# A six-stage Perceiver kernel: the up projection and its weight transposes moved behind the gate projection, more staging slots, padded latent keys, pointer operands in the search

**Profiler page.** The page is one execution under the profiler, slowest core; times in us unless marked ns, Lnnn a source line. Parts: engine busy times, 40 slices in busy tenths (PEclk is TensorE's granted clock), DMA queues, the critical chain, the costliest instruction groups (busy, mean ns, idle before and its releaser), DMA issues.

```text
span 474.4 us, 7454 instructions
## 1 busy us (share of the span) xinstructions
PE 439.1 (93%) x2851; PEld 329.0 (69%) x2851; DVE 215.3 (45%) x564; ACT 173.2 (37%) x515; POOL 77.9 (16%) x89
## 2 busy tenths in 40 slices
PE   5999999999999979999999199999999999999984
PEld 4596796797589566599998046585766866675552
DVE  4213233134132543399999821332535235543555
ACT  4322322232231541547666103337445245441020
POOL 4421021003002100114413201121322013000001
PEclk9999999999999999999999679999999999999997
DMA  8961500920480498031522501991676140040000
GB/s 297 370 240 59 208 1 8 358 80 0 153 291 1 149 346 247 4 93 58 202 68 83 183 1 53 328 373 42 226 263 236 36 171 8 1 178 1 0 1 11
DMA packets 40819, 64.38 MB, mean 136 GB/s; under 512 B 3950, under 2 KB 21518, under 8 KB 40784
## 3 DMA queue, kind: packets, MB, share of 16 engines
q1 hardware_dynamic: 40304, 63.64, 38.5%
q10 hardware_dynamic: 224, 0.23, 0.1%
q0 software_dynamic: 256, 0.04, 0.1%
HBM read 63.77 MB, written 0.13 MB: 135 GB/s over the span
## 4 chain that ended last, share of the span: by engine, by line
PE 70%; DVE 19%; DMA 4%; ACT 2%; issue 2%; SPq 1%; POOL 1%; POOLq 0%; DVEq 0%
PE bankA L534 29%; PE bankTO L713 6%; PE bankW L730 6%; PE bankA L514 5%; PE bankS L684 5%; DVE work L1451 3%; PE bankTO L693 3%; DVE work L1433 3%; DMA wq_sb<-in_L_attn_w_gate 2%; DMA wq_sb<-in_L_xattn_Wq 2%; DVE small L1453 2%; PE bankW L817 2%; PE bankA L630 2%; PE bankA L579 1%; DVE small L1435 1%
## 5 line engine op out<-in xcount | busy, mean ns | idle before, releaser
L534 PE MATMUL bankA<-wv_hi,ctx_hi 128*128 128x256 f32 x256 | 74.7, 292 | 0.0
L534 PE MATMUL bankA<-wv_hi,ctx_lo 128*128 128x256 f32 x256 | 72.4, 283 | 0.0
L534 PE MATMUL bankA<-wv_lo,ctx_hi 128*128 128x256 f32 x256 | 72.4, 283 | 0.0
L534 PEld LDWEIGHTS bankA<-wv_hi,ctx_hi 128*128 128x128 f32 x256 | 49.0, 191 | 3.1 <-issue 2.6
L534 PEld LDWEIGHTS bankA<-wv_lo,ctx_hi 128*128 128x128 f32 x256 | 49.1, 192 | 0.6 <-issue 0.5
L534 PEld LDWEIGHTS bankA<-wv_hi,ctx_lo 128*128 128x128 f32 x256 | 49.0, 192 | 0.0
L1215 DVE COPY kv<-bankA 128x512 f32<-128x512 f32 (+1 forms) x22 | 14.8, 678 | 50.4 <-PE bankA L534 45.6
L534 PE MATMUL bankA<-wk_hi,ctx_hi 128*128 128x256 f32 x128 | 37.1, 290 | 0.0
L534 PE MATMUL bankA<-wk_lo,ctx_hi 128*128 128x256 f32 x128 | 36.2, 283 | 0.0
L534 PE MATMUL bankA<-wk_hi,ctx_lo 128*128 128x256 f32 x128 | 36.2, 283 | 0.0
L1142 POOL TENSOR_TENSOR wk_lo<-wk_in,wk_hi 128x1024 fp32r<-128x1024 f32 x8 | 19.0, 2374 | 104.4 <-ACT wk_hi L950 104.4
(11 more groups left out here) (235 smaller groups left out, 823.1 us busy)
## 6 DMA issues: line engine op xcount, KB each, us to landing
wo_sb<-in_L_xattn_Wo SPq DMA_DIRECT2D x8, 2048.0 KB, 8.8
wq_sb<-in_L_xattn_Wq SPq DMA_DIRECT2D x7, 2048.0 KB, 9.0
wk_in<-in_L_xattn_Wk SPq DMA_DIRECT2D x8, 512.0 KB, 7.3
wv_in<-in_L_xattn_Wv SPq DMA_DIRECT2D x8, 512.0 KB, 8.2
wq_sb<-in_L_ffn_w SPq DMA_DIRECT2D x12, 256.0 KB, 3.4
wq_sb<-in_L_attn_w_gate SPq DMA_DIRECT2D x10, 256.0 KB, 4.6
wq_sb<-in_L_attn_w_up SPq DMA_DIRECT2D x10, 256.0 KB, 5.8
wo_sb<-in_ctx SPq DMA_DIRECT2D x8, 256.0 KB, 4.7
```

What stands on the lines that cost most here:

```text
L534: mm = pe.matmul(dst, st(a, k), mv(b, k), start=(k == 0 and n == 0), stop=(k == KT - 1 and n == 2))
```

**Timings so far.**

| what | us |
|---|---|
| profiled execution, time / span | 476.19 / 474.4 |
| TensorE / VectorE / ScalarE / GpSimd busy | 439.1 / 215.3 / 173.2 / 77.9 |
| gate projection, start | 191.84 |
| up projection (L796 into bankTO), start and length | 196.52, 4.80 |
| first count of the search (L1433), start | 198.19 |
| last matmul of the fill, end | 259.85 |
| end of the last VectorE operation of the search (L1475) | 271.4 |
| L1435 (64 values, tensor_scalar), started 202.86 | 0.22 |
| L1437 (128 values, scalar_tensor_tensor), started 203.11 / 222.52, mean of 15 | 0.85 / 2.23, 0.343 |
| GpSimd tensor_tensor, started 202.25 / 222.35 / 253.21 | 1.68 / 2.37 / 2.37 |
| mean granted clock, 260 to 272 and 272 to 285 (no time: share of full speed) | 0.69, 0.76 |
| eight matmuls L844 of 512 columns at full clock | 1.87 |

**Reference program.**

```python
x = x + cross_attention(layernorm(x), ctx)            # 32 heads, 8 kv heads of 128
# second stage: gated feed-forward; half of the gate values, the smallest, are set to zero
s = silu(xn @ w_gate.T)                                # 64 x 1376
_, idx = top_k(-abs(s), 688); s[rows, idx] = 0
x = x + (s * (xn @ w_up.T)) @ w_down.T
x = x + swiglu_ffn(layernorm(x))                       # w12, w3
# fourth stage: keys are 512 context tokens and the 32 latents, RMS norm on q and k
kv = concatenate([ctx, xn], axis=1)
x = x + softmax(q @ k.T / sqrt(128)) @ v @ Wo
x = x + causal_attention(layernorm(x))
x = x + gelu(bit_linear(x))
```

**Change tried.** The 11 up transposes and the up projection go into the fill of the search, each tile evicted by ScalarE; GpSimd's product with the gate follows them. The gate transposes now write to `late` (the place that the up weights take afterwards), and the staging slots grow from 8 to 16, eight of them in `kv`. The 32 latent keys of a unit are padded with zeros to 128 in the transposed probabilities and in the values, and GpSimd clears the padding once. In the search, `scalar_tensor_tensor` on one value per partition becomes `tensor_scalar` with two operands from memory. For the third pair of the fourth stage the query projection of the next pair moves ahead of two context tiles.

```diff
-STG = 8
+STG = 16
...
-            fill = [("wg", t) for t in range(IT)] + [("wu", t) for t in range(IT)]
-            loops[0, p] = spread(fill, (3, 4, 4, 4, 3))
+            fill = [("wg", t) for t in range(IT)]
+            loops[0, p] = spread(fill, (3, 3, 3, 2, 0))
...
+    up_tiles = [("wu", t) for t in range(IT)]
     search, n = [], 0
     for i, item in enumerate(c0[2:] + c1):
-        after = (0, 0, 0, 1, 2, 3)[(i + 2) % 6]
-        search += [item] + w_tiles[n:n + after]
-        n += after
+        if i < 4:
+            search += [item] + up_tiles[3 * i:3 * i + 3]
+        else:
+            after = (1, 2, 1, 2, 1, 1)[i % 6]
+            search += ([UP] if i == 5 else []) + [item] + (w_tiles[n:n + after] if i > 5 else [])
+            n += after if i > 5 else 0
...
-            fill = fill[:2] + [("Q", 1, p + 1), ("LN", 1, p + 1)] + fill[2:5] \
+            narrow = [("Q", 1, p + 1), ("LN", 1, p + 1)]
+            fill = (fill[:2] + narrow if p < NP - 2 else narrow + fill[:2]) + fill[2:5] \
...
-        gT = kv[:, PAIR:PAIR + KT * I1].rearrange("p (k i) -> p k i", k=KT)
+        gT = late[:, 0:KT * I1].rearrange("p (k i) -> p k i", k=KT)
...
-                    pe.transpose(a[0:L, 0:P], Pr[:, n % 2, S:KLEN], ident).then_inc(a_full, 1)
+                    pe.transpose(a[:, 0:P], Pr[:, n % 2, S:PLEN], ident).then_inc(a_full, 1)
...
-                    mm = pe.matmul(o, vl[:, p % 2, b, c], PTl[0:L, n % 2, :], start=False, stop=True)
+                    mm = pe.matmul(o, vl[:, p % 2, b, c], PTl[:, n % 2, :], start=False, stop=True)
...
-            for w, dst, s, names in ((gT, bankS, gate_done, "wg"), (uT, bankTO, up_done, "wu")):
+            projection(gT, bankS, "wg").then_inc(gate_done, 1)
...
+            full(pool, ("sT", 1))
+            link(pool.memset(Pr[:, :, KLEN:PLEN], 0.0))
+            pool.memset(vl[:, :, :, :], 0.0).then_inc(pad_zero, 1)
...
-                link(dve.scalar_tensor_tensor(out=cand, in0=flip, scalar=-step, in1=following,
-                                              op0=ALU.mult, op1=ALU.add))
+                link(dve.tensor_scalar(cand, flip, -step, following, ALU.mult, ALU.add))
...
-                both(lambda own, other: dve.scalar_tensor_tensor(out=flip[own, :], in0=cnt[own, :],
-                                                                 scalar=cnt[other, :], in1=need[own, :],
-                                                                 op0=ALU.add, op1=ALU.is_ge))
-                link(dve.scalar_tensor_tensor(out=low, in0=flip, scalar=step, in1=following,
-                                              op0=ALU.mult, op1=ALU.add))
+                both(lambda own, other: dve.tensor_scalar(flip[own, :], cnt[own, :], cnt[other, :], need[own, :],
+                                                          ALU.add, ALU.is_ge))
+                link(dve.tensor_scalar(low, flip, step, following, ALU.mult, ALU.add))
```

More of the change, by code:

```diff
@@ L43 @@
 KDROP = I1 // 2
+UP = ("up",)
 HALF = I1 // 2
@@ L137, in bank_plan @@
              "QT": c2[7:8], "LS": c2[8:9]}
-    order += fills["x1"] + [("x", 1)] + search + [("sT", 0), ("sT", 1)]
+    order += fills["x1"] + [("x", 1)] + [name for name in search if name != UP] + [("sT", 0), ("sT", 1)]
     order += fills["x2"] + [("x", 2)] + fills["hT"] + [("hT",)] + fills["x3"] + [("x", 3)]
@@ L199, in perceiver, with stage @@
         late = sb("late", [P, IT * D + 4 * D])
-        stage = wq_sb[:, :, :].rearrange("p k n -> p (k n)").rearrange("p (s n) -> p s n", s=STG)
+        stage_wq = wq_sb[:, :, :].rearrange("p k n -> p (k n)").rearrange("p (s n) -> p s n", s=8)
+        stage_kv = kv[:, 2 * PAIR:2 * PAIR + 8 * D].rearrange("p (s n) -> p s n", s=8)
+        def stage(i):
+            s = i % STG
+            return (stage_wq if s < 8 else stage_kv)[:, s % 8, :]
         bitw = sb("bitw", [P, 3, D])
-        work = sb("work", [P, 5184])
+        work = sb("work", [P, 5376])
         rows = sb("rows", [P, P])
@@ L232, in perceiver @@
         bW = late[:, 5120:5120 + KT * D].rearrange("p (k n) -> p k n", k=KT)
[L235 to L241, removed]
+        PLEN = S + P
+        Pr = work[:, 0:2 * PLEN].rearrange("p (r k) -> p r k", r=2)
+        PT = work[:, 1280:1280 + 2 * 512].rearrange("p (r k g) -> p r k g", r=2, k=4)
+        PTl = work[:, 2304:2304 + 256].rearrange("p (r g) -> p r g", r=2)
+        qnat = work[:, 2560:2560 + 512]
+        qT = work[:, 3072:3072 + 512].rearrange("p (u g) -> p u g", u=4)
+        oT = work[:, 3584:3584 + 512].rearrange("p (h t) -> p h t", h=8)
+        lat = work[:, 4096:4096 + 256]
         gs, up, mag = [work[:, i * HALF:(i + 1) * HALF] for i in range(3)]
@@ L268, in perceiver @@
         norms = [n for n in order if n[:2] in (("K", 1), ("Q", 1), ("LN", 1))]
-        vl = work[0:L, 4160:5184].rearrange("p (r b n) -> p r b n", r=2, b=B)
+        vl = work[:, 4352:5376].rearrange("p (r b n) -> p r b n", r=2, b=B)
         def bias_seed(pe, dst, r, **kw):
@@ L307, in perceiver @@
         s_done, h_done = sem("s_done"), sem("h_done")
+        pad_zero = sem("pad_zero")
         mag_done, up_copied, gu_done = sem("mag_done"), sem("up_copied"), sem("gu_done")
@@ L396, in load_stage @@
                 full(sp, stage_order[i - STG] if i >= STG else ("Q", 0, NP - 1))
-                dst = stage[:, i % STG, :]
+                dst = stage(i)
                 if kind == "wd" and t < IT - 1:
@@ L428, in _ @@
             load_wq(0, 3)
+            load_wo(0, 2)
             for n in stage_order[:STG]:
                 load_stage(n)
-            load_wo(0, 2)
             load_kv((1, 0))
             load_wo(0, 3)
-            for n in stage_order[STG:2 * IT + STG]:
+            for n in stage_order[STG:2 * IT + STG - 8]:
                 load_stage(n)
             load_kv((1, 1))
-            for n in stage_order[2 * IT + STG:3 * IT + STG]:
+            for n in stage_order[2 * IT + STG - 8:3 * IT + STG - 8]:
                 load_stage(n)
             load_kv((1, 2))
-            for n in stage_order[3 * IT + STG:]:
+            for n in stage_order[3 * IT + STG - 8:]:
                 load_stage(n)
@@ L627, in weight_tile, with projection @@
                     if kind == "wd":
-                        mm = pe.transpose(a[0:r, k * P:(k + 1) * P], stage[:, i % STG, k * P:k * P + r], ident)
+                        mm = pe.transpose(a[0:r, k * P:(k + 1) * P], stage(i)[:, k * P:k * P + r], ident)
                     else:
-                        mm = pe.transpose(a[:, k * P:k * P + r], stage[0:r, i % STG, k * P:(k + 1) * P],
+                        mm = pe.transpose(a[:, k * P:k * P + r], stage(i)[0:r, k * P:(k + 1) * P],
                                           ident[0:r, 0:r])
                 mm.then_inc(a_full, 1)
+            def projection(w, dst, kind):
+                emptied(pe, (kind, IT - 2))
+                emptied(pe, (kind, IT - 1))
+                for c in range(2):
+                    for k in range(KT):
+                        for h in range(2):
+                            o = h * HALF + c * CW
+                            mm = pe.matmul(dst[h * T:(h + 1) * T, c, 0:CW], xT[:, k, :], w[:, k, o:o + CW],
+                                           start=(k == 0), stop=(k == KT - 1))
+                return mm
             def keep_clock(n):
@@ L663, in general @@
                     bit_scale()
+                elif name == UP:
+                    projection(uT, bankTO, "wu").then_inc(up_done, 1)
                 elif kind == "bb":
@@ L695, in turn_probs @@
                 if layer:
+                    if (p, u) == (0, 0):
+                        pe.wait_ge(pad_zero, 1)
                     a = take(("LP", p, u))
-                    pe.transpose(a[0:L, 0:P], Pr[:, n % 2, S:KLEN], ident).then_inc(a_full, 1)
+                    pe.transpose(a[:, 0:P], Pr[:, n % 2, S:PLEN], ident).then_inc(a_full, 1)
             def outputs(layer, p, u):
@@ L1000, in general @@
                     squares(name, P if kind == "Q" else T, 4 if kind == "Q" else 2)
-                elif kind in ("wg", "wu") and name[1] % 2 == 0:
+                elif name == UP:
+                    act.wait_ge(up_done, 1)
+                    act.activation(up.rearrange("p (c n) -> p c n", c=2), bankTO[:, :, 0:CW], ACT.Copy)\
+                       .then_inc(up_copied, 1)
+                elif kind == "wu" or kind == "wg" and name[1] % 2 == 0:
                     r = tile_rows(name[1])
@@ L1037, in copy_turned @@
                 if layer:
-                    copy(("LP", p, u), PTl[0:L, r, :], bank(("LP", p, u))[0:L, 0:P])
+                    copy(("LP", p, u), PTl[:, r, :], bank(("LP", p, u))[:, 0:P])
             def cross(layer, p):
@@ L1082, in _ @@
             act.activation(mag, gs, ACT.Abs).then_inc(mag_done, 1)
-            act.wait_ge(up_done, 1)
-            act.activation(up.rearrange("p (c n) -> p c n", c=2), bankTO[:, :, 0:CW], ACT.Copy).then_inc(up_copied, 1)
             for name in fills["search"]:
```

(15 more changed lines are left out.)

**Predicted.** TensorE was taken as the limit up to the gate projection, then VectorE's search up to the masked product. The terms 7 + 4.6 + 2.5 + 4 = 18 us gave 459.5 us, range 453 to 466.

**Outcome.** The kernel now needs 3.6% less time.

The changed kernel takes 460.44 us (median of four runs, 459.81 to 461.46) against 477.97 us for the kernel before; the ratio is 0.9635, with a 95% interval from 0.9607 to 0.9664, so it is about 17.5 us faster. The profiled execution took 459.81 us, with a span of 458.0.

What follows compares the result with a forecast made beforehand.

Steps and rivals of the forecast that it cites:

- Ahead of the gate projection: Before the gate projection: 11 up tiles (4.8 us) and waiting for gate tile slots (2.4 us) go; 7 us off in all.
- In the search: VectorE's search: the new form replaces three stretched scalar_tensor_tensor operations and is not stretched, 4.6 us less; search about 70, fill 68.
- The reason for the stretching: In the search, scalar_tensor_tensor on one value per partition is stretched while GpSimd's tensor_tensor runs; a tensor_scalar kept its 0.22 us.
- The clock behind the search: After the search: TensorE's 11.6 us of idleness nearly vanish and the low clock with them; with the transposes about 2.5 us.
- In the fourth stage: Latent product and transposes behind it: padding saves up to 0.34 us in each of 16 units, counted as 4 us.
- The way to the other side: In the fill: TensorE waits for a bank at each of ScalarE's 34 evictions, 20 us, about 480 us; slower 0.03.

**Why the prediction was right in its time, and where it missed.**

The forecast was 459.5 us, with 453 to 466 as its range; measured were 460.44 us. The main cause is that the up transposes left the time before the gate projection and went, with the up projection, into TensorE's fill under the search, together with the staging slots that let the gate tiles arrive in time. The kernel before with these two alone took 464.27 us, 15.0 less than the 479.28 that the kernel before took in that session. Padding the latent keys alone gave 4.5 us. The new search operations gave nothing on top of the rest: with the old ones put back the kernel took the same 460.44 us.

Four terms made the sum, and one of them failed. That the sum came out within 1 us is luck in part: in the traces the search gave 3.0 us less than forecast, and the other three terms gave 1.6 more together; the medians lie 17.5 us apart, the two traces 16.4.

**Ahead of the gate projection, 7 us forecast, 8.24 measured.** The mechanism held: 11 transposed tiles less, and no wait for slots. The split was mis-sized. It was put as 4.8 us of tiles and 2.4 us of slots. With 8 slots the changed kernel took 466.49 us, 6.0 more, and its gate projection came 5.6 us later: TensorE waited 3.8 us for a gate tile, and the work behind the wait took 1.7 us more at a granted clock of 0.66. So the slots are worth 5.6 us, and of the 8.24 the tiles have 2.6. The forecast took the wait alone, 2.4 us, as the trace of the kernel before had it; there the clock did not fall behind it (1.00 from 170 to 175 us). In two other kernels with the same work up to there the clock did fall, to 0.69 and 0.66, and this stretch took 1.2 to 1.7 us more; against those the tiles have 3.9 to 4.4 us, near their 4.8.

**In the search, 4.6 us forecast, 1.62 measured; this step failed.** It said that the search stays just longer than the fill (70 against 68 us), so that shorter VectorE operations shorten the stretch. The fill took 73.2 us. Of the 5 us between, 3.3 are idle time, most of it waits for banks that ScalarE keeps while it normalises keys; the 1.9 us of additional busy time were not taken apart. So the limit passed from VectorE to TensorE's fill: with the old search operations put back the changed kernel took the same 460.44 us, and with 8 steps of the search left out 460.1 us, though VectorE then ended 16.7 us earlier. The operations themselves were worth having where VectorE was the limit: alone in the kernel before they took the time from the gate projection to the masked product from 79.63 to 74.2 us. Their own cost had not been seen, though: an operation on one value per partition takes 0.214 us with two operands from memory, where scalar_tensor_tensor took 0.160. Over 63 of them that is 3.4 us, so the forecast 4.6 us were 1.2 by themselves; in the kernel before the rest of the 5.4 us came from two further operations that no longer started within one of GpSimd's.

The reason for the stretching held, but was too narrow. The prediction blamed scalar_tensor_tensor alone; in the kernel before a scan (3.75 us for 1.59) and a tensor_scalar on 688 uint16 values (2.42 for 0.40) were stretched as well beside GpSimd's tensor_tensor. The Trainium skill, "GPSIMD Engine Reference", section Specifications, says that GpSimd shares SBUF interfaces with VectorE, with contention for VectorE instructions that have two SBUF inputs or run in a two-port mode. For two inputs the traces agree: the scan and scalar_tensor_tensor have two, and tensor_scalar on one value, with operands from memory as scalars, kept 0.21 us within a GpSimd operation of 2.37 us. Why the tensor_scalar on 688 values, with one input, was stretched no row shows.

**The clock behind the search, 2.5 us forecast, 2.71 measured.** The kernel before left TensorE idle for 11.6 us; the granted clock was 0.69 from 260 to 272 us and 0.76 to 285, between the two levels of 1.2 and 2.4 GHz, and the 22 matmuls of the `w_down` product took 7.38 us. In the changed kernel TensorE is idle for only 1.3 us there, the granted clock is 1.00, and they take 5.34 us. With the new search operations alone TensorE was still idle for 6.2 us, and they took 6.96.

**In the fourth stage, 4 us forecast, 4.17 measured.** Padding the 32 latent keys to 128 took the latent product from 0.41 to 0.22 us in 16 units, and the transposes from 0.59 to 0.44 in the 12 that have them right behind it. That is 4.8 us in all; with the padding alone this stretch got 3.9 us shorter, and where the rest went was not taken apart. The mechanism held. The size is luck in part: the forecast had up to 0.34 us in each of 16 units, which is 5.4, and gave no reason for counting 4. The Trainium skill, "TensorEngine Tiling (Array Packing)", section Key Properties, says that changing the tiling mode drains TensorE. The rows are in line with that, though none shows the mode itself: with 32 rows the product and the 128-row work behind it both took longer, at the same count of columns.

**The way to the other side** was that ScalarE, which evicts all 34 weight tiles of the fill, would make TensorE wait 0.6 us at each, 20 us. Waits of that kind came, but only 3.3 us of them, six in all, four of them at weight tiles.

**What to carry to other kernels.**

When two engines take turns as the limit, put the work of the one under the time of the other, and then ask again which of them ends last: a part that shortened the old limit (here 5.4 us) can be worth nothing beside the move. Look at what stands ahead of a late load in its queue: with more slots the gate tiles were issued 32 us earlier, ahead of the 2 MB that had held them back, and since the clock can fall behind a wait, the wait can cost more than its own length (here 3.8 us of waiting, 5.6 us of time). A matmul with few rows inside a run of full ones can cost more than a full one (here 0.41 us for two passes against 0.22); padding its rows with zeros can be cheaper.

**What the runs showed of the hardware.**

- A stretched VectorE operation ended when GpSimd's did: of 160 ns elsewhere, it started at 203.11 and 222.52 us, within GpSimd's tensor_tensor, and ended at 203.96 and 224.75, where GpSimd's ended at 203.93 and 224.72.
- The stretching between VectorE and GpSimd goes both ways: in one row GpSimd's tensor_tensor of 128x4, 1.01 us elsewhere, took 2.29 us when it started 0.09 us behind VectorE's scan. (GpSimd's spans are rough in these profiles.)
- On one value per partition, tensor_scalar with two operands from memory took 0.054 us more than scalar_tensor_tensor with one (0.214 against 0.160 us with 128 partitions, 0.270 against 0.216 with 64), and 0.061 us more than tensor_scalar with one (0.209 us with 64).
- Waits of 3.8, 2.3 and 2.1 us for a load were followed by granted clocks of 0.66, 0.69 and 0.66 over 5 us; in the trace of the kernel before 2.4 us of waiting were followed by 1.00.
